# Second attention of a two-layer model: token groups outside and heads inside, heads summed in PSUM, column sums by an all-ones matrix

## The diff under test

- The second attention runs its 64 steps with the 4 token groups outside and the 16 heads inside. The output projections of 16 heads accumulate in PSUM, and VectorE multiplies the result with silu once per group. The loop is unrolled.
- Column sums come from a matmul of an all-ones 128x128 matrix with the probabilities (split in two parts), 512 columns wide. ScalarE copies the result to SBUF, VectorE multiplies V by it, ScalarE rounds the product, and GpSimd takes the remainder.
- Heads' weights are split once by GpSimd in the first layer, written to DRAM, and loaded (1 MB per step) into a ring of 4 buffers, three of them during the experts' stage.
- The output projection lags two steps behind. Silu becomes tanh on ScalarE and a multiply on VectorE.

```diff
@@ layer 0, GpSimd: 8 pieces of 128x512 per batch @@
+            if b is not None and h % 8 < 4:
+                split_head(b, h // 8, h % 8)
...
+            if piece < 2:
+                m = pool.tensor_copy(head[:, 0, cols], head_raw[:, par, cols])
+            else:
+                m = pool.tensor_tensor(head[:, 1, cols], head_raw[:, par, cols], head[:, 0, cols].bitcast(F32), ALU.subtract)
@@ attention1, GpSimd @@
-            pool.tensor_tensor(whi[:, par], raw[:, par], zeros[:, 0:raw.shape[2]], ALU.add).then_inc(whi_ok, 1)
-            pool.tensor_tensor(wlo[:, par], raw[:, par], whi[:, par].bitcast(F32), ALU.subtract).then_inc(wlo_ok, 1)
+            pool.tensor_tensor(vlo[:], vc[:], vhi[:].bitcast(F32), ALU.subtract).then_inc(vlo_ok, 1)
+            pool.tensor_tensor(plo[:], probs[:].rearrange("p b k -> p (b k)"), phi[:].bitcast(F32), ALU.subtract).then_inc(probs_lo_ok, 1)
@@ attention1, TensorE @@
-            for c in range(4):
-                last = mm(psC[:, c:c + 1], probs[:, c // 2, P * (c % 2):P * (c % 2 + 1)], one[:], start=True, stop=True)
+            mm(psC[:], ones_r[:], phi[:], start=True, stop=False)
+            pe.wait_ge(probs_lo_ok, s + 1)
+            mm(psC[:], ones_r[:], plo[:], start=False, stop=True).then_inc(c_ok, 1)
...
+        for s in range(NS + 2):
+            if s < NS:
+                pe.wait_ge(ring_in[s % RING1], 16 * (s // RING1 + 1))
+                for j in range(2):
+                    wait(pe, plo_ok[j], s)
+                    proj(s, j, psQK[j], p_ok[j])
+            if 2 <= s <= NS:
+                out_proj(s - 2)
+            if s < NS:
+                scores(s)
+            if 1 <= s <= NS:
+                column_sums(s - 1)
+                values(s - 1)
@@ attention1, ScalarE @@
+        for s in range(NS + 2):
+            if 1 <= s <= NS:
+                scale_first(s - 1)
+            if s >= 2:
+                v_hi(s - 2)
+            if s < NS:
+                qk_hi(s, 0)
+                qk_hi(s, 1)
+            if 1 <= s <= NS:
+                probs_high(s - 1)
+            if s % NH == 0 and s > 0:
+                tanh_of(s // NH - 1)
+            if s < NS:
+                exps(s, 0)
+            if 1 <= s <= NS:
+                copy_c(s - 1)
+            if s < NS:
+                exps(s, 1)
@@ attention1, VectorE @@
-            for i in range(4):
-                dst = s1[:, 4 * s.g + i]
-                m = dve.scalar_tensor_tensor(dst, psO[i // 2][:, 256 * (i % 2):256 * (i % 2) + 256], csum[:, i:i + 1], dst, ALU.mult, ALU.add)
+            dve.tensor_tensor(vc[:], psV[:], c_sb[:], ALU.mult).then_inc(vc_ok, 1)
...
+        for s in range(NS + 2):
+            if s >= 2:
+                scale_values(s - 2)
+            if 1 <= s <= NS:
+                reciprocals(s - 1)
+            if s < NS:
+                proj_lo(s, 0)
+            if 1 <= s <= NS:
+                add_probs(s - 1, 0)
+                add_probs(s - 1, 1)
+            if s < NS:
+                proj_lo(s, 1)
+                mix_in(2 * s)
+            if s % NH == 1 and NH < s < NS:
+                product(s // NH - 1)
+            if s < NS:
+                row_max(s, 0)
+                row_max(s, 1)
+                mix_in(2 * s + 1)
+            if s % NH == 0 and s > 0:
+                silu(s // NH - 1)
```

More of the change, by code:

```diff
@@ L119, in layer0 @@
     wait_done = t["wait_done"]
-    raw = sb("raw_qkvo", [P, 4, 2, 256])
-    fold = [sb("fold0", [P, 8, 256]), raw_dn]
+    with ExitStack() as only_at_first:
+        raw = only_at_first.enter_context(nc.sbuf_tensor("raw_qkvo", [P, 4, 2, 256], F32))
+        fold = [only_at_first.enter_context(nc.sbuf_tensor("fold0", [P, 8, 256], F32)), raw_dn]
+    head_raw = sb("head_raw", [P, 2, 1024])
+    head = sb("head_hi_lo", [P, 2, 1024], F32R)
+    head_in = [sem("head_in0"), sem("head_in1")]
+    head_split, head_stored = sem("head_split"), sem("head_stored")
     had = sb("had", [P, P])
@@ L234, in step @@
                 restack(a)
+            if a is not None and h == 9:
+                load_head(a, 0)
             if before is not None and h == 10:
                 store_x2(before)
+            if a is not None and h == 13:
+                load_head(a, 1)
         def prepare(a):
@@ L251, in prepare @@
             restack(a)
+            sp.wait_ge(whi_ok, HI["o"])
+            sp.wait_ge(wlo_ok, LO_DVE["k"])
+            sp.wait_ge(wlo_pool_ok, LO_POOL["o"])
+            for par in range(2):
+                sp.dma_start(head_raw[:, par], args["heads"][par]).then_inc(head_in[par], 16)
             sp.dma_start(x2[:, 4:16], tiles(args["x"])[:, 4:16]).then_inc(x_in, 16)
         drive(sp, prepare, step)
+        sp.wait_ge(head_stored, 16 * NH)
         sp.wait_ge(stacked[0], 192 * (NB // 2))
@@ L524, in step @@
                 values(a)
+            if b is not None and h in (5, 13):
+                store_head(b, (5, 13).index(h))
             if b is None:
@@ L1341, in step @@
             sp.dma_start(out[s.n], y[:, s.yq]).then_inc(stored[s.yq], 16)
+            if isinstance(s.n, int) and 20 <= s.n < 23:
+                sp.dma_start(wr[s.n - 20][:].bitcast(F32), heads_dram[s.n - 20]).then_inc(t["ring_in"][s.n - 20], 16)
         drive(sp, step, 0)
@@ L1345, in _, with attention1 @@
             sp.wait_ge(stored[q], 16 * (NBLK // 4))
[L1348 to L1371, removed]
+RING1 = 4
+def attention1(nc, ctx, t, xhi, xlo, f, x2_dram, routed, heads_dram, wr, args, out):
+    NH, NG = 16, 4
+    NS = NH * NG
     SCALE = 128.0 ** -0.5
@@ L1407, in attention1 @@
[L1407 to L1411, removed]
@@ L1412, in attention1 @@
-    p_ok = [sem("a1_q_ok"), sem("a1_k_ok")]
-    phi_ok = [sem("a1_qhi_ok"), sem("a1_khi_ok")]
-    plo_ok = [sem("a1_qlo_ok"), sem("a1_klo_ok")]
-    block = ctx.enter_context(nc.Block())
[L1417 to L1426, removed]
+    ring_in = t["ring_in"]
@@ new lines, in attention1 @@
+    gathered = [sem(f"gathered{i}") for i in range(4)]
+    p_ok, phi_ok, plo_ok = ([sem(x + n) for x in "qk"] for n in ("_ok", "hi_ok", "lo_ok"))
+    scores_ok, max_ok, exp_ok, rden_ok, first_ok, probs_ok, probs_hi_ok, probs_lo_ok = (
+        sem(n) for n in ("scores_ok", "max_ok", "exp_ok", "rden_ok", "first_ok", "probs_ok", "probs_hi_ok", "probs_lo_ok"))
+    c_ok, c_copied, v_ok, vc_ok, vhi_ok, vlo_ok, o_ok = (sem(n) for n in ("c_ok", "c_copied", "v_ok", "vc_ok", "vhi_ok", "vlo_ok", "o_ok"))
@@ new lines, in attention1, with mix_of @@
+    mixed, tanh_ok, silu_ok, prod_ok, sum_ok, x2_in, out_stored = (
+        sem(n) for n in ("mixed", "tanh_ok", "silu_ok", "prod_ok", "sum_ok", "x2_in", "out_stored"))
+    block = ctx.enter_context(nc.Block())
+    tiles = lambda z: z.rearrange("(i p) d -> p i d", p=P)
+    group = lambda g: slice(4 * g, 4 * g + 4)
+    both = lambda z, g, b: z[:, 4 * g + 2 * b:4 * g + 2 * b + 2].rearrange("p t d -> p (t d)")
+    def mix_of(m):
+        g, k, j = m // 32, m % 32 // 4, m % 4
+        return 4 * g + j, k
@@ L1428, in _, with weight @@
+    def weight(s, j, part, c):
+        return wr[s % RING1][:, part, 256 * j + P * c:256 * j + P * (c + 1)]
     @block.sync
     def _(sp):
[L1430 to L1443, removed]
+        for s in range(NS):
+            if s >= 3:
+                wait(sp, o_ok, s - 3)
+                sp.dma_start(wr[s % RING1][:].bitcast(F32), heads_dram[s % NH]).then_inc(ring_in[s % RING1], 16)
+            if s % NH == 6:
+                g = s // NH
+                wait(sp, sum_ok, 2 * g)
+                sp.dma_start(x2g[:], tiles(x2_dram)[:, group(g)]).then_inc(x2_in, 16)
+            if s % NH == 5 and s > NH:
+                g = s // NH - 1
+                sp.wait_ge(sum_ok, 2 * g + 2)
+                sp.dma_start(tiles(out)[:, group(g)], f[:, group(g)]).then_inc(out_stored, 16)
@@ L1445, in _ @@
+        for b in range(2):
+            sp.wait_ge(sum_ok, 2 * NG - 1 + b)
+            last = slice(4 * NG - 4 + 2 * b, 4 * NG - 2 + 2 * b)
+            sp.dma_start(tiles(out)[:, last], f[:, last]).then_inc(out_stored, 16)
+        sp.wait_ge(out_stored, 16 * (NG + 1))
     @block.gpsimd
     def _(pool):
[L1447 to L1451, removed]
-            pool.tensor_tensor(whi[:, par], raw[:, par], zeros[:, 0:raw.shape[2]], ALU.add).then_inc(whi_ok, 1)
-            pool.wait_ge(whi_ok, 2 * i + par + 1)
-            pool.tensor_tensor(wlo[:, par], raw[:, par], whi[:, par].bitcast(F32), ALU.subtract).then_inc(wlo_ok, 1)
@@ L1456, in gather @@
[L1456 to L1491, removed]
+        def gather(m):
+            tile, k = mix_of(m)
+            wait(pool, mixed, m - 3)
+            pool.indirect_dma_start(yg[:, m % 4], None, routed["y_dram"],
+                                    bass.IndirectOffsetOnAxis(ap=routed["slots"][:, tile, k:k + 1], axis=0)).then_inc(gathered[m % 4], 16)
@@ new lines, in v_lo, with probs_low, add_x2 @@
+        def v_lo(s):
+            pool.wait_ge(vhi_ok, s + 1)
+            wait(pool, o_ok, s)
```

(152 more changed lines are left out.)

165 lines of the change are left out of this document (58 added, 107 removed).

## The program it belongs to

```python
# 2048 tokens of width 256 in 8 blocks of 256; 16 heads of width 128
def attention1(xn, w_qkv, w_o):
    qkv = einsum('bsh,hf->bsf', xn, w_qkv).reshape(8, 256, 3, 16, 128)
    q, k, v = ...                                   # each (8, 16, 256, 128)
    probs = softmax(einsum('bhqd,bhkd->bhqk', q, k) / sqrt(128))
    values = einsum('bhqk,bhkd->bhkd', probs, v)    # = v[k] * sum over q of probs[q, k]
    return values as (8, 256, 2048) @ w_o           # sums over the 16 heads

# the routed experts' outputs of a token, 8 of them, are weighted and summed: f
out = x + attention1(xn) * silu(f)
```

## Where the time went without the edit

| what | value |
|---|---|
| median of 3 runs | 1309.53 us |
| the profiled execution's own time | 1309.94 us |
| its span in the trace | 1308.1 us |
| TensorE matmul busy | 1214.0 us (93%) |
| VectorE busy | 950.8 us (73%) |
| ScalarE busy | 690.4 us (53%) |
| GpSimd busy | 497.2 us (38%) |

### One profiled run, no edit

The page is one execution under the profiler, slowest core; times in us unless marked ns, Lnnn a source line. Parts: engine busy times, 40 slices in busy tenths (PEclk is TensorE's granted clock), DMA queues, the critical chain, the costliest instruction groups (busy, mean ns, idle before and its releaser), DMA issues. The chain is left out here.

```text
span 1308.1 us, 28235 instructions
## 1 busy us (share of the span) xinstructions
PE 1214.0 (93%) x8562; PEld 1115.9 (85%) x8563; DVE 950.8 (73%) x2489; ACT 690.4 (53%) x2069; POOL 497.2 (38%) x476
## 2 busy tenths in 40 slices
PE   4999999999986989999999699999999999999994
PEld 3999999999974769999999588888888888888884
DVE  7456455555557869666666488888888888888888
ACT  4666666666652654444444245554555555555554
POOL 5112211221112447666665133444434444434422
PEclk8899999999988989999999899999999999999998
DMA  7522442244019216555558611111111111111112
GB/s 234 128 43 51 91 87 41 51 89 88 1 33 393 90 55 182 169 169 170 169 170 142 189 41 50 49 50 44 47 45 48 48 48 44 46 37 42 32 32 72
DMA packets 81752, 118.06 MB, mean 90 GB/s; under 512 B 11024, under 2 KB 64912, under 8 KB 81680
## 3 DMA queue, kind: packets, MB, share of 16 engines
q1 hardware_dynamic: 65792, 77.39, 20.9%
q0 software_dynamic: 13824, 37.77, 11.7%
q10 hardware_dynamic: 2064, 2.10, 0.5%
HBM read 81.56 MB, written 35.65 MB: 90 GB/s over the span
## 5 line engine op out<-in xcount | busy, mean ns | idle before, releaser
L1464 POOL DMA_INDIRECT yg<-y_scratch,slots x128 | 133.7, 1044 | 320.3 <-DVE mix L1632 205.9
L1565 ACT ACTIVATE e<-psS,negmax 128x256 f32<-128x256 f32 x256 | 118.3, 474 | 234.7 <-DVE negmax L1641 234.7
L1247 POOL DMA_INDIRECT xg<-xn_scratch,ids x160 | 155.4, 972 | 95.4 <-PE psXr L1259 76.9
L1268 PE MATMUL psGr<-xT,wgu 128*128 128x128 f32 x1280 | 171.5, 277 | 2.3 <-issue 1.9
L1268 PEld LDWEIGHTS psGr<-xT,wgu 128*128 128x128 f32 x1280 | 156.9, 193 | 4.1 <-issue 3.1
L721 POOL TENSOR_TENSOR hlo<-hid,hhi 128x256 fp32r<-128x256 f32 x64 | 47.2, 738 | 267.6 <-ACT hhi L466 267.6
L1641 DVE TENSOR_REDUCE negmax<-psS 128x2 f32<-128x512 f32 x128 | 88.5, 692 | 48.0 <-PE psS L764 46.4
L449 ACT ACTIVATE e<-e,negmax 128x128 f32<-128x128 f32 x128 | 51.3, 401 | 116.8 <-DVE negmax L575 116.3
L1616 DVE SCALAR_TENSOR_TENSOR s<-psO,csum,s 128x256 f32<-128x256 f32 x256 | 106.2, 477 | 2.3
L1600 DVE SCALAR_TENSOR_TENSOR probs<-e,rden,probs_first 128x256 f32<-128x256 f32 x128 | 88.5, 732 | 22.4 <-ACT probs_first L1570 22.2
L1288 ACT ACTIVATE xT<-psXr 128x256 f32<-128x256 f32 x160 | 61.5, 384 | 66.5 <-PE psXr L1259 65.6
(11 more groups left out here) (308 smaller groups left out, 4088.2 us busy)
## 6 DMA issues: line engine op xcount, KB each, us to landing
y_scratch<-y SPq DMA_DIRECT2D x160, 128.0 KB
expert_w<-in_experts SPq DMA_DIRECT2D x4, 3072.0 KB, 27.6
raw_head<-in_heads SPq DMA_DIRECT2D x16, 512.0 KB, 3.3
qst<-qk_scratch SPq DMA_DIRECT2D x42, 128.0 KB, 4.3
kst<-qk_scratch SPq DMA_DIRECT2D x42, 128.0 KB, 4.0
qk_scratch<-qch SPq DMA_DIRECT2D x8, 512.0 KB, 2.8
qk_scratch<-kch SPq DMA_DIRECT2D x8, 512.0 KB, 6.0
xg<-xn_scratch,ids POOLq DMA_INDIRECT x160, 3.0
```

Source lines behind the costliest of these rows:

```text
L1247: pool.indirect_dma_start(xg[:, q], None, routed["xn_dram"], bass.IndirectOffsetOnAxis(ap=ids[:, n:n + 1], axis=0)).then_inc(gathered[q], 16)
L1268: m = pe.matmul(psG[b.k % 2][:, P * j:P * (j + 1)], wgu[:, b.k % 2, 256 * c + P * j:256 * c + P * (j + 1)], xT[:, b.k % 2, c * P:(c + 1) * ...
L1464: pool.indirect_dma_start(yg[:, q], None, routed["y_dram"], bass.IndirectOffsetOnAxis(ap=routed["slots"][:, s.head, 2 * s.g + j:2 * s.g + ...
L1565: m = act.activation(e[:, c], psS[b][:, 256 * i:256 * i + 256], ACT.Exp, bias=negmax[:, c:c + 1], accum_out=den[:, c:c + 1])
```

## On the chip

Change in run time: +1.4%.

The changed kernel takes 1329.72 us, the median of four runs (1328.15 to 1330.18), beside 1310.23 us before: a ratio of 1.0144, with a 95% interval of 1.0124 to 1.0165. It is slower by 1.4%. The forecast was slower too, with 1350 us in a range of 1265 to 1395: the time lies in the range, but the loss is 19.5 us where about 40 had been named.

The account below looks back on a forecast made before the run. A loop through ScalarE and VectorE, not TensorE, was to bound the second attention's steps at 9.2 us. Steps +43, start and tail -10, borders +6, first layer +3 on 1309.5 gave about 1351; predicted 1350 us, range 1265 to 1395.

Parts of the forecast that it names:

- TensorE bound the steps before: Second attention before the change: TensorE holds its steps, 8.53 us on average, 7.88 us where GpSimd splits nothing.
- The 537.3 us of the forecast: Second attention before: distance from first to last row maximum, read as 63 steps of 8.53 us.
- could run the new one in 7.4 us: Second attention after: without splits and half the column sums' 0.95 us, TensorE alone needs about 7.4 us per step.
- A hidden loop through ScalarE and VectorE: Second attention's steps: this loop, from exponentials round to exponentials, becomes longer than TensorE's 7.4 us of work.
- TensorE was forecast to idle 1.8 us per step: Second attention after: TensorE waits about 1.8 us in each step of 9.2 us.
- The loop takes 9.2 us: Second attention's step: 7.35 us to K's remainder plus about 1.85 for scores and maximum; 64 steps give +43 us.
- the scaling started after 2.66 us and not 2.85: Within the loop: scaling of first probabilities starts 2.85 us after the exponentials, against 2.57 before the change.
- GpSimd's two subtractions: Second attention's steps: two per step, about 1.3 us each, can hold VectorE's probability additions; nothing counted.
- Earlier start and shorter tail: Ends of the second attention: preloaded weights start it earlier and the tail shortens, together -10 us.
- Group borders: Second attention: three boundaries between token groups, with tanh, silu and product, cost +6 us.
- contention in the first layer: First layer: GpSimd's weight splits contend with VectorE, +3 us.
- the sum of +42: Whole kernel: steps +43, ends -10, borders +6 and first layer +3, added to 1309.5 us.

## Afterwards

### Why the prediction had the sign right and the size wrong

The change made the kernel 1.4% slower (1329.72 against 1310.23 us; the spans differ by 18.2 us) because a step of the second attention is no longer held by TensorE's work but by a round trip in which TensorE waits for V's remainder (the part of V that its rounding leaves over), which now comes from GpSimd. TensorE's busy share of the stretch from 750 to 1290 us fell from 96% to 88% (519.2 to 475.6 of 540 us), and the steps still grew from 8.52 to 8.80 us, which is 17.6 of the 18.2 us. Two round trips are nearly equal. One leads through V: scores, column sums and V's projection on TensorE, V scaled, reciprocals, first probabilities scaled, V rounded, its remainder taken by GpSimd, then the output projection, behind which the next scores stand. The other shares its first part and ends through K: the probability additions, then K's remainder, then the scores. With most of V's remainder left out the kernel took 1318.2 us, with most of K's left out 1332.6, with both 1301.6; the 63 steps took 542.5, 554.8 and 528.7 us, against 554.1 with all in place. Neither cut alone would have shown it: the V path leads by 0.18 us per step, and only both cuts together bring 28 us and a time below the kernel before.

Point by point:

- *TensorE bound the steps before, and could run the new one in 7.4 us.* The first half stands: before, a step without a weight split took 7.88 us, and TensorE was 96% busy in the steps. (The 537.3 us of the forecast reach to the second maximum of the last step; from first to first they are 536.6, or 8.52 per step.) The 7.4 us were reached in no run; the shortest step seen is 8.24 us. TensorE was forecast to idle 1.8 us per step and stood still for 0.89 of 8.65 us in the step read, so its own work there fills up to 7.76 us.
- *A hidden loop through ScalarE and VectorE (exponentials, first probabilities scaled, Q and K rounded, K's remainder, scores) comes to hold the step.* That a loop over other engines comes to hold it was right, but not which. The forecast's loop is the runner-up: K's remainder ended 0.29 us before the scores started. It left out the V path, by which the scores wait for the output projection and that for GpSimd: TensorE waited 62.3 us for V's remainder between 760 and 1300 us.
- *The loop takes 9.2 us.* This is the step that failed, the term that was mis-sized. A step takes 8.65 us, and 0.55 x 64 = 35 us of the forecast were never there. From the first exponential, the scaling started after 2.66 us and not 2.85, the rounded K was done after 5.24 and not 5.6, K's remainder after 6.73 and not 7.35. Of these 0.62 us, 0.19 are the earlier start of the scaling, and some 0.34 come from adding whole durations: on one engine the next instruction starts just before the listed end of the one before. The scaling is listed with 0.91 us and the next operation starts after 0.82, V's rounding with 0.61 and the next after 0.52, Q's remainder with 0.69 and the next after 0.61, the additions with 0.91 and the next after 0.83. Scores and row maximum took 1.92 where 1.85 was put.
- *GpSimd's two subtractions, of about 1.3 us each, can hold the additions on VectorE; nothing is counted for it.* To count nothing was right: they took 1.27 and 1.40 us, and no addition lasted longer than 0.52 us, where before one had lasted 2.59. Their cost came by another way, as a link of the V path.
- *Earlier start and shorter tail give -10.* They gave +0.6. The preloaded weights did shorten the gap between the experts' stage and the first row maximum from 15.6 to 9.8 us, but the three loads of 1 MB held that stage back, and its last output copy started at 738.8 in place of 734.4 us. With the loads issued behind the stage, it ended 5.2 us earlier, the gap grew from 9.8 to 14.2 us, and the kernel took 1329.0 us, nearly the same. The tail, from the last step's row maximum, became 2.0 us longer: the output projection runs two steps behind, and the path through V's remainder stands there uncovered; with most of that remainder left out the tail was 19.9 us in place of 23.6.
- *Group borders cost +6, contention in the first layer +3.* The three borders cost about 9.1 us (554.1 less 63 steps of 8.65). The first layer cost nothing: the last remainder of its hidden values starts at 373.3 us, before at 373.8, though GpSimd's busy time from 100 to 200 us rose from 20.9 to 38.7 us.

In sum: the steps were forecast at +43 and the borders at +6, measured together +17.6; start and tail -10, measured +0.6; the first layer +3, measured 0. Two errors of opposite sign, 31 us in the steps and 11 us at the ends, and the 3 us of the first layer left the sum of +42 at 24 us above the 18.2 by which the span grew.

What order alone can do was tried in two ways, with all the work in place. With V rounded before the probabilities are scaled and K's remainder taken before the additions, the kernel took 1336.8 us: the later probabilities delayed the column sums, for which TensorE waited 0.85 us, and behind these stand the projections of V, Q and K, for the last of which K's rounding, its remainder and then the additions waited (a step of 8.91 us). With K's remainder ahead of the additions again, but V rounded behind the scaling as in the changed kernel, the reciprocals ahead of V scaled, V's projection ahead of the column sums and all exponentials ahead of their copy, it took 1317.5 us (8.47 us). So there is a third round trip, through the probabilities' remainder and the column sums, coupled with the other two, and which of the three leads hangs on the order. Whether some other order of the same work beats the kernel before stays open; no run showed one.

The Trainium skill, Perfetto Trace Analysis, section Identifying the Most-Contended Engine, advises to optimize the engine with the highest occupancy first, and to judge TensorE's headroom by its weight loads and the floating-point work done in the time, not by how long matmuls are busy. Here that engine was TensorE (matmuls 93%, weight loads 85% of the span before), 22 us of its matmul time went, and the kernel lost 1.4%. The next section of that page, Optimization Strategy, has the step that finds the cause: look for the gaps on the engine and for what ends them; the gap of 0.89 us ahead of the output projection, ended by V's remainder, is that gap.

### What to carry to other kernels

Before taking work off the engine that is busy all the time, walk every path that leads from one step's result to the next step's start, over all engines and through the queue order of each, and compare each with the time that the busy engine will have left; the longest of them is the new step. Sum such a path by distances between starts, not by durations. When two paths are close, cut each one alone and both together, since a single cut can gain nothing though it removes a real cause.

### What the runs showed of the hardware

On ScalarE and VectorE an instruction that waited for nothing else started 0.08 to 0.09 us before the listed end of the one ahead of it, at each of the four pairs named above; these 0.34 us are about half of the 0.62 us by which the forecast's loop was too long.

GpSimd and VectorE held each other up less than the kernel before suggested. There a GpSimd subtraction of 2.44 us had stretched two additions to 3.06 us. In the kernel in which only V's rounding and K's remainder were moved forward, a multiply-add on VectorE with operands in SBUF started at 1101.65 under GpSimd's subtraction (1100.79 to 1102.06) and took 0.69 us in place of 0.48. Its end at 1102.34 lies 0.28 us behind the end of the subtraction. The Trainium skill, SBUF — State Buffer, section Terms, calls the port pair that the two engines share exclusive, held for a whole instruction, with the loser fully blocked. Both observations agree in that VectorE's instruction ended behind GpSimd's, by 0.28 us each time (the two additions at 1107.43, the subtraction at 1107.15). The 0.28 us are less than the 0.48 that a multiply-add takes alone, so part of it was done by then; the meeting cost 0.21 us. Not every overlap costs: in the changed kernel the remainder of Q on VectorE, which reads a PSUM tile, ran from 1106.67 to 1107.36 wholly under GpSimd's subtraction (1106.23 to 1107.50) and took its usual 0.69 us.

Three loads of 1 MB, issued within 4 us of each other, brought the DMA share of 520 to 530 us to 1.01 (0.58 before) and TensorE's busy time in it from 10.0 to 6.7 us. Over the stage they cost 5.2 us, by the kernel in which they were moved behind it; in the kernels with other edits the stage took 3 to 4 us more again. They were not spread over the stage in any run.
